# Attention on one core: where in a slot TensorE does the value products

## The edit

Within a slot the value products (`times_v`) are issued directly behind the eight score matmuls, and the transposes and projections behind the value products. No other engine's program is touched, and no wait is added or dropped.

```diff
                         if unit_valid(u + 2):
                             by_query(2 * s + n // 2, n % 2)
+                    if s == 0:
+                        if unit_valid(u - 1):
+                            times_v(SLOTS - 1, u - 1, (j - 1) % NBUF)
+                    elif unit_valid(u):
+                        times_v(s - 1, u, j)
                     if s == 0 and unit_valid(u + 1):
                         transpose_max()
                     if s == 2 and unit_valid(u - 1):
...
                         project_v()
                     if s == 6 and unit_valid(u + 4):
                         project_qk()
-                    if s == 0:
-                        if unit_valid(u - 1):
-                            times_v(SLOTS - 1, u - 1, (j - 1) % NBUF)
-                    elif unit_valid(u):
-                        times_v(s - 1, u, j)
```

## The computation

```python
for e in range(4):                       # 4 experts x 8 batches = 32 units of work
    q = (xg @ wq[e] + bq[e]).reshape(b, s, 16, 8)
    k = (xg @ wk[e] + bk[e]).reshape(b, s, 16, 8)
    v = (xg @ wv[e] + bv[e]).reshape(b, s, 16, 8)
    att = jnp.einsum('bqhd,bkhd->bhqk', q, k) * 0.5
    att = softmax(where(valid, att, -1e9), axis=-1)
    y = jnp.einsum('bhqk,bkhd->bqhd', att, v).reshape(b, s, d)
    y = y @ wo[e] + bo[e]
    out = out.at[bidx, order].add(wg[..., None] * y)
```

## Where the time went without the edit

| quantity | before |
|---|---|
| median of the timed runs | 936.48 us |
| the profiled execution: its own time | 938.78 us |
| span in the trace | 937.0 us |
| PE busy, whole span | 732.2 us (78%) |
| DVE busy, whole span | 681.1 us (73%) |
| ACT busy, whole span | 513.1 us (55%) |
| last attention, 481 to 929 us of the span: PE, DVE, ACT busy | 431.47, 359.33, 320.98 us |
| granted TensorE clock there | 0.99 |
| value products, L833 | 2560 records, 205.4 us busy |
| row maxima, L936 | 640 reduces, 682 ns each, 407.6 us busy |

### Its profile

The page is one execution under the profiler, slowest core; times in us unless marked ns, Lnnn a source line. Parts: engine busy times, 40 slices in busy tenths (PEclk is TensorE's granted clock), DMA queues, the critical chain, the costliest instruction groups (busy, mean ns, idle before and its releaser), DMA issues.

```text
span 937.0 us, 20279 instructions
## 1 busy us (share of the span) xinstructions
PE 732.2 (78%) x7105; PEld 369.4 (39%) x7105; DVE 681.1 (73%) x1414; ACT 513.1 (55%) x646; POOL 229.1 (24%) x218
## 2 busy tenths in 40 slices
PE   3599999675046106883699999999999999999997
PEld 3234444232044004662234444444444444444443
DVE  7678885368977063886578888888888888888861
ACT  3216777426504022443227777777777677777675
POOL 3323310000004000334332232232233233233200
PEclk9559999878568557995559999999999999999998
DMA  6122210000003892000212221211212222222200
GB/s 176 37 67 68 56 54 3 1 0 0 0 1 43 92 116 32 4 2 0 67 52 56 71 60 53 75 53 55 72 53 60 66 55 60 64 61 56 71 3 6
DMA packets 82267, 44.98 MB, mean 48 GB/s; under 512 B 11432, under 2 KB 79592, under 8 KB 82218
## 3 DMA queue, kind: packets, MB, share of 16 engines
q1 hardware_dynamic: 82218, 44.33, 20.6%
HBM read 4.30 MB, written 1.25 MB: 6 GB/s over the span
## 4 chain that ended last, share of the span: by engine, by line
PE 36%; DVE 8%; issue 5%; ACT 2%; SPq 1%; DVEq 0%; DMA 0%; POOL 0%; ACTq 0%
PE ps_av L833 12%; PE ps_sc L802 8%; DVE row_max L936 6%; PE ps_mx L817 3%; PE ps_pj L769 3%; PE ps_pj L790 2%; PE ps_pj L781 2%; ACT attn_av L875 2%; PE ps_pj L791 2%; PE ps_pj L761 1%; DVE attn_o L956 1%; PE ps_pj L770 1%; DVE rden L954 1%; SPq L1027 1%; PE ps_pj L754 1%
## 5 line engine op out<-in xcount | busy, mean ns | idle before, releaser
L936 DVE TENSOR_REDUCE row_max<-ps_mx 128x2 f32<-128x512 f32 x640 | 407.6, 682 | 86.6 <-PE ps_mx L817 82.0
L924 ACT ACTIVATE prob<-ps_sc 128x1024 f32<-128x1024 f32 x320 | 327.8, 1024 | 150.0 <-PE ps_sc L802 148.5
L817 PE MATMUL ps_mx<-region 62*128 62x256 bf16 x1280 | 227.0, 288 | 13.4 <-DVE row_max L936 10.9
L833 PE MATMUL ps_av<-prob,v_aug 128*32 128x256 f32 x2560 | 205.4, 392 | 11.5 <-ACT attn_av L875 10.1
L802 PE MATMUL ps_sc<-region 64*128 64x256 bf16 x1280 | 205.3, 274 | 0.0
L802 PEld LDWEIGHTS ps_sc<-region 64*128 64x128 bf16 x1280 | 96.2, 94 | 137.4 <-issue 100.1
L1008 POOL TENSOR_TENSOR unit_work<-unit_work,zero_col 128x512 bf16<-128x512 f32 x40 | 41.6, 1040 | 371.3 <-ACT unit_work L905 371.3
L817 PEld LDWEIGHTS ps_mx<-region 62*128 62x128 bf16 x1280 | 86.9, 96 | 60.3 <-DVE row_max L936 44.5
L833 PEld LDWEIGHTS ps_av<-prob,v_aug 128*32 128x32 f32 x2560 | 51.4, 108 | 70.9 <-issue 48.6
L1704 DVE TENSOR_TENSOR prob<-ps_mx,region 128x384 f32<-128x384 f32 x64 | 33.8, 551 | 28.3 <-PE ps_mx L1588 20.8
L1010 POOL TENSOR_TENSOR unit_work<-unit_work 128x512 f32<-128x512 f32 x40 | 47.3, 1182 | 3.1
(11 more groups left out here) (254 smaller groups left out, 973.8 us busy)
## 6 DMA issues: line engine op xcount, KB each, us to landing
region<-unit_work SPq DMA_DIRECT2D x480, 64.0 KB
region<-unit_work SPq DMA_DIRECT2D x12, 512.0 KB, 13.8
region<-max_split SPq DMA_DIRECT2D x80, 8.0 KB
out<-x_normed SPq DMA_DIRECT2D x8, 128.0 KB, 1.9
region<-ctx_tok_T SPq DMA_DIRECT2D x24, 8.0 KB
prob<-in_L_ffn_wq SPq DMA_DIRECT2D x1, 256.0 KB, 3.1
prob<-in_L_ffn_wk SPq DMA_DIRECT2D x1, 256.0 KB, 3.8
wv_T<-in_L_ffn_wv SPq DMA_DIRECT2D x1, 256.0 KB, 4.2
```

The source lines that it names most:

```text
L817: mm = pe.matmul(t.ps_mx[:, half % 2, hl * S:(hl + 1) * S], t.qs[low:low + MAX_ROW, columns(j2, at + qt * P, P)], t.ks[low:low + MAX_ROW, ...
L833: mm = pe.matmul(t.ps_av[hl * QUAD:(hl + 1) * QUAD, g // 2 * S:(g // 2 + 1) * S], v_aug, t.prob[:, s % 4, hl * S:(hl + 1) * S], start=(odd ...
L924: act.activation(t.prob[:, s % 4, :], t.ps_sc[:, s % 2, :], ACT.Exp).then_inc(prob, 1)
L936: v.tensor_reduce(t.mx[:, j % 2, o, 2 * pair:2 * pair + 2, qt], t.ps_mx[:, half % 2, :].rearrange("p (h k) -> p h k", h=2), AX_X, ALU.max) ...
```

## Expected

PE was taken as nearly always busy, with DVE's row maxima close behind. A loss of 0.3 to 0.5 us over some 38 units gave 11 to 19 us, taken as 10: 946.5 us, range 933 to 958.

## On the chip

Change in run time: +2.5%.

With the value products directly behind the scores the kernel takes 962.1 us (median of four runs, 959.84 to 962.73) where the kernel before, on the same chip, takes 937.6 us (median of four runs too): 24.5 us or 2.5% more, ratio 1.0254, 95% interval 1.0234 to 1.0275. The profiled execution has a span of 960.4 us, 23.4 us above the 937.0 before.

The account below looks back on a forecast made before the run.

Parts of the forecast that it names:

- The direction and the mechanism: Both attentions: small pieces come about 0.6 us later in their slot, delaying each DVE step that waits; slower, chance 0.70.
- The normalisation: Summed values' transpose comes later, so attn_o and two reduces end later; slot 4's scores wait, net loss 0.3 us a unit.
- The split of the maxima: DVE's split waits for its transpose and pushes the next reduces by about 0.2 us, where PE already stands for them.
- the sum: Loss of 0.3 to 0.5 us a unit, over some 38 steady units 11 to 19 us.
- The deduction for the tile shapes: The changed order between tile shapes on PE may give some loss back, so 10 us was taken from 11 to 19.
- The number of units: Some 38 steady units were taken to pay the loss of 0.3 to 0.5 us each.
- the opposite case: DVE's slack absorbs both delays and two PE waits vanish, some 15 us less: 921 us; chance of faster 0.18.
- two waits of PE: In the opposite case PE's waits of 0.15 and 0.26 us a unit vanish, some 15 us less.

## Review

### Why the prediction of 946.5 us fell short of the 962 us measured

The main cause of the 24.5 us is shown: VectorE gets the results of three small pieces (the transposes of the maxima and of the summed values, and the output projection) one group of value products later, 0.57 us from its start (714.34) to the next matmul's (714.91) in the trace before, and PE then stands for VectorE. With those three pieces back ahead of the value products, and the other three still behind them, the kernel took 937.63 us against 937.69 before. With one of the three moved alone, the slot of that piece kept its length and a later one grew. (A unit of work has slots 0 to 7; a slot's time runs from its first score matmul to the next slot's.)

- **The direction and the mechanism were right.** The prediction said that each VectorE step which waits for a small piece starts later and pushes the reduces. The kernel's trace shows it: PE's loads for the scores by query waited 39.8 us for the reduces between 500 and 900 us, 13.8 before.
- **The normalisation was sized right.** The prediction gave a net loss of 0.3 us a unit for the later normalisation of the summed values, which holds the scores of slot 4. Slot 4 grew by 0.46 us and slot 3 shrank by 0.14, where PE had waited for the normalised output: together 0.32. Moving the transpose of the summed values alone cost 13.1 us, and there slot 3 paid: the transpose of the output stood for the normalised output, 10.8 us between 500 and 900 us, 1.9 before.
- **The split of the maxima was sized right.** The split, VectorE's step on the transposed maxima, was to push the next reduces by about 0.2 us; 0.22 us came, in slot 2. With the transpose of the maxima moved alone, slot 2 lost the same, slot 3 gave 0.145 us back and slot 4 took 0.044, so 0.11 us a unit were left, 3.5 us in all.
- **The failed step: the sum counted two delayed VectorE steps, and there are three.** The third, the addition of the projected output, stands ahead of the reduces of slot 5; it begins after an idle time of 1.21 us where VectorE stood 0.31 to 0.43 before, and slot 6 grew by 0.25 us. With the output projection alone moved, the kernel took 12.9 us more. With this term the predicted 0.3 to 0.5 us a unit becomes 0.55 to 0.75; 0.79 was measured. The change of 24.5 us is that of 31 units at 0.79 us, so by an estimate the missing 0.25 us are some 8 us of it.
- **The deduction for the tile shapes failed too.** The sum gave 11 to 19 us, and 10 was taken because a new order of tile shapes might give something back. No row showed that, and there is no such gain: with the projection of v and the value products exchanged, slot 5 took 1.755 us, 1.752 before, and with the projection of q and k exchanged with them (and the pieces for VectorE left in place) slot 6 took 2.170 us, 2.176 before. The Trainium skill (TensorEngine Tiling (Array Packing), section Tiling Modes) says that a change of tiling mode drains the array. Both orders have the same number of such changes in a slot, and the equal slots of the trace agree with that.
- **The number of units was too high, an error the other way.** The sum used 38 steady units, where the measured change is that of 31. The 0.79 us hold for the units in the middle of the last attention; that stage grew by 21.0 us (477.7 to 498.7), which is 0.66 us over its 32 units, and everything ahead of it, the first attention's 8 units included, by 2.4 us.
- **The gain that the opposite case counted on is not there.** For a faster kernel the prediction let two waits of PE vanish, 0.15 us a unit for the normalised output (attn_o) and 0.26 for ScalarE's copy of the summed values. The copy by ScalarE still held the value products of slot 1 (7.1 us between 500 and 900 us, 7.4 before), as the prediction's sum had it. The wait for attn_o did vanish from slot 3, but with only the pieces for ScalarE moved, slot 3 was 0.145 us shorter and slot 4 0.148 us longer: PE waited for the next reduce instead.

What stays open is how the three losses add up. Alone they cost 13.1, 12.9 and 3.5 us, 29.5 together, and the whole change 24.5 (a unit: 0.32, 0.50 and 0.11 us, 0.93 together, and 0.79); a late step was paid in different slots, depending on which piece meets it first (the late output addition cost 0.50 us in slot 5 when the projection of v stood ahead of the value products, 0.25 us in slot 6 when it stood behind them), but no run separates the terms of the difference.

### What to carry to other kernels

When work is reordered on a busy engine, list for each moved result which engine takes it and what stands behind that step in the taker's own program; every such step is a term of the sum, and one left out was worth 0.25 us of 0.79 here. A second engine that is busy some 80% of a stretch (VectorE here: 359.33 of 448 us) may have no slack where it counts: a part of its idle time lay elsewhere (0.88 us a unit ahead of one run of reduces, none ahead of the split and the reciprocal), and late starts went back to PE. A wait that a reordering removes is a gain only if the next thing PE meets is ready: with only the pieces for ScalarE moved, 0.145 us less in slot 3 became 0.148 us more in slot 4.

### What the runs showed of the hardware

The prediction thought that the place of the full-array matmuls, ahead of the value products in column quarters or behind them, might matter. It made no measurable difference by itself: slot 5, where in two kernels the projection of v stood behind them, took 1.752 to 1.755 us in all kernels but the one in which it waited for the output addition. The granted clock was 0.99, the upper of its two levels, over the last attention both before and after, so the waits did not cost clock.
